# A graph network kernel: padding only the last edge tile, edge lists moved by ScalarE, early place loads, a store in pieces

**Profiler page.** The page is one execution under the profiler, slowest core; times in us unless marked ns, Lnnn a source line. Parts: engine busy times, 40 slices in busy tenths (PEclk is TensorE's granted clock), DMA queues, the critical chain, the costliest instruction groups (busy, mean ns, idle before and its releaser), DMA issues. The chain is left out here.

```text
span 4131.8 us, 261836 instructions
## 1 busy us (share of the span) xinstructions
PE 3744.7 (91%) x99855; PEld 3569.3 (86%) x99856; DVE 3573.3 (86%) x5783; ACT 2001.5 (48%) x5432; POOL 2755.2 (67%) x4756
## 2 busy tenths in 40 slices
PE   5888768888879999899998999999998999989998
PEld 4777668888769999899988999899996999989997
DVE  7999968888778888799987888799996888879998
ACT  4888868888721111466651111156663111136664
POOL 3756433333236666899984666699995566679998
PEclk8888889999989999999999999999999999999999
DMA  1010079999837777566646777666663677756665
GB/s 36 14 15 14 14 256 337 333 342 339 301 115 241 249 241 248 171 182 180 180 121 200 244 245 244 226 164 180 180 181 112 236 245 245 244 183 180 181 180 144
DMA packets 586269, 800.05 MB, mean 194 GB/s; under 512 B 126790, under 2 KB 528154, under 8 KB 586170
## 3 DMA queue, kind: packets, MB, share of 16 engines
q1 hardware_dynamic: 550106, 719.89, 55.8%
q0 software_dynamic: 36064, 78.85, 6.4%
HBM read 672.34 MB, written 126.04 MB: 193 GB/s over the span
## 5 line engine op out<-in xcount | busy, mean ns | idle before, releaser
L1338 PE MATMUL pre_ps<-rows_a,hot_ab 128*128 128x64 bf16 x21609 | 1296.6, 193 | 40.5 <-ACT rows_a L1435 23.2
L1563 POOL TENSOR_TENSOR message<-message 128x448 f32<-128x448 f32 x1029 | 1302.8, 1303 | 5.2 <-ACT message L1488 3.9
L1338 PE MATMUL pre_ps<-table,hot_ab 128*128 128x64 bf16 x21609 | 1295.7, 193 | 7.4 <-issue 7.4
L1338 PEld LDWEIGHTS pre_ps<-rows_a,hot_ab 128*128 128x128 fp8e4 x21609 | 1127.5, 98 | 66.9 <-issue 43.6
L1338 PEld LDWEIGHTS pre_ps<-table,hot_ab 128*128 128x128 fp8e4 x21609 | 1129.8, 98 | 9.8 <-issue 9.8
L1624 DVE TENSOR_TENSOR message<-message 128x448 f32<-128x448 f32 x1029 | 1004.1, 976 | 16.8 <-POOL message L1563 16.8
L1488 ACT ACTIVATE message<-pre_ps,mask 128x64 f32<-128x64 f32 x3087 | 745.3, 313 | 441.4 <-PE pre_ps L1385 416.6
L1612 DVE SCALAR_TENSOR_TENSOR message<-pre_ps,all_w 128x448 f32<-128x448 f32 x1029 | 642.5, 624 | 279.3 <-PE pre_ps L1338 197.8
L1385 PE MATMUL pre_ps<-table,hot_ab 128*128 128x64 bf16 x21609 | 805.1, 194 | 61.3 <-DVE message L1641 46.1
L1385 PEld LDWEIGHTS pre_ps<-table,hot_ab 128*128 128x128 fp8e4 x21609 | 756.8, 98 | 84.7 <-issue 77.2
L1595 DVE TENSOR_REDUCE logit<-message 128x7 f32<-128x448 f32 x1029 | 626.3, 609 | 0.0
(11 more groups left out here) (174 smaller groups left out, 5012.1 us busy)
## 6 DMA issues: line engine op xcount, KB each, us to landing
hot_ab<-hot_scratch SPq DMA_DIRECT2D x2058, 224.0 KB, 4.0
hot_scratch<-hot SPq DMA_DIRECT2D x343, 336.0 KB, 5.9
both<-hot_scratch SPq DMA_DIRECT2D x147, 784.0 KB, 5.1
places<-slots_scratch POOLq DMA_DIRECT2D x196, 224.0 KB, 6.4
places<-slots_scratch POOLq DMA_DIRECT2D x98, 336.0 KB, 7.2
slots_scratch<-bins SPq DMA_DIRECT2D x392, 16.0 KB, 1.4
out<-res SPq DMA_DIRECT2D x1, 1536.0 KB
raw<-in_src SPq DMA_DIRECT2D x1, 768.0 KB
```

Of the source, the lines that this page charges most:

```text
L1338: last = nc.tensor.matmul(pre_ps[g][:, j, :], hot[:, b, g, end, j * P:(j + 1) * P].bitcast(FP8), table, start=end + part == 0, stop=end == ...
L1563: pool.tensor_tensor(message[:, g, :, 1, :], message[:, g, :, 0, :], top[:, g, :, 0, :, 1], ALU.subtract).then_inc(s["rest_ready"], 1)
```

**Starting point.**

| | before |
|---|---|
| median of 3 runs | 4141.88 us |
| lowest, highest | 4132.85, 4142.33 us |
| profiled execution, its own time | 4133.5 us |
| its span | 4131.8 us |
| granted PE clock, mean | 0.964 of full speed |
| busy: PE, DVE, ACT, POOL | 91%, 86%, 48%, 67% |
| DMA | 800.05 MB, mean 194 GB/s |

**Computes.**

```python
h = relu(layernorm(x));  x = x + segment_sum(h[src], dst, 6250)
h = relu(layernorm(x));  y = out = h
for l in range(3):                       # row, col = src, dst
    f1 = relu(y[row] @ nb_W[l] + nb_b[l]);  f2 = relu(y[col] @ self_W[l] + self_b[l])
    a = relu(concat([f1, f2], 1) @ att1_W[l] + att1_b[l]) @ att2_W[l] + att2_b[l]
    mask = clip(sigmoid(a) * 1.5 - 0.45, 0, 1)
    s = clip((segment_sum(mask, row) + 1e-6) ** -0.5, 0, 10)
    y = segment_sum((mask * s[row] * s[col]) * y[col], row, 6250);  out = out + y
return x + out
```

**Modification.** In `load_inputs` only the last tile of each edge list is filled with the padding value, and the loads of the full tiles do not wait for it. ScalarE moves the turned lists out of PSUM where VectorE did. Two casts of the block numbers are dropped: the key is computed from the integers. The places of the first two rows of blocks are issued by GpSimd in the block of `first_table`; buffer and semaphores are allocated around both functions. In `store` the sum and the store go in four pieces.

```diff
@@ -256,10 +256,11 @@
         with phase(nc, "padded loaded rows_padded rows_loaded converted turned taken counted step", again=True) as (s, block):
             @block.sync
             def _(sp):
-                sp.wait_ge(s["padded"], 2)
                 for e, ends in enumerate((src, dst)):
                     sp.dma_start(raw[e][:, 0:full, :],
                                  ends[0:full * P * P].rearrange("(j q e) -> q j e", q=P, e=P)).then_inc(s["loaded"], 16)
+                sp.wait_ge(s["padded"], 2)
+                for e, ends in enumerate((src, dst)):
                     if chunks:
                         at = full * P * P
                         sp.dma_start(raw[e][0:chunks, full, :],
@@ -287,11 +288,21 @@
                 nc.tensor.matmul(turn_ps[0][0][0:1, 0, 0:k.NB], k.ones[:, 0:1], sooner_n[:, :], start=True, stop=True)\
                     .then_inc(s["counted"], 1)

+            @block.scalar
+            def _(act):
+                for e, ends in enumerate((k.srci, k.dsti)):
+                    act.wait_ge(s["turned"], e + 1)
+                    for i, t in enumerate(turn_ps[e]):
+                        z = min(4 * P, k.NT - i * 4 * P)
+                        move = nc.scalar.activation(ends[:, i * 4 * P:i * 4 * P + z],
+                                                    t[:, :, :].rearrange("p j q -> p (j q)")[:, 0:z], ACT.Copy)
+                    move.then_inc(s["taken"], 1)
+
             @block.vector
             def _(dve):
                 step = Chain(dve, s["step"])
                 for e in range(2):
-                    nc.vector.memset(raw[e][:, :, :], k.PAD).then_inc(s["padded"], 1)
+                    nc.vector.memset(raw[e][:, full:tiles, :], k.PAD).then_inc(s["padded"], 1)
                 nc.vector.memset(k.res[:, :], 0.0).then_inc(s["rows_padded"], 1)
                 dve.wait_ge(s["padded"], 2)
                 dve.wait_ge(s["loaded"], 16 * n_loads)
@@ -303,21 +314,12 @@
                                              first[:, :].unsqueeze(1).to_broadcast([P, k.NB, tiles]), ALU.is_gt))
                 nc.vector.tensor_reduce(sooner_n[:, :], sooner[:, :, :], X, ALU.add).then_inc(s["counted"], 1)
                 for e, ends in enumerate((k.srci, k.dsti)):
-                    dve.wait_ge(s["turned"], e + 1)
-                    for i, t in enumerate(turn_ps[e]):
-                        z = min(4 * P, k.NT - i * 4 * P)
-                        move = nc.vector.tensor_copy(ends[:, i * 4 * P:i * 4 * P + z],
-                                                     t[:, :, :].rearrange("p j q -> p (j q)")[:, 0:z])
-                    move.then_inc(s["taken"], 1)
                     dve.wait_ge(s["taken"], e + 1)
                     step(nc.vector.tensor_single_scalar(blk[e][:, :], ends[:, :], 7, ALU.logical_shift_right))
                     inner = raw_f[e][:, :, :].rearrange("p j q -> p (j q)")[:, 0:k.NT].bitcast(I32)
                     step(nc.vector.tensor_single_scalar(inner, ends[:, :], P - 1, ALU.bitwise_and))
                     step(nc.vector.tensor_scalar(k.place1[:, e, :], inner, 1.0, None, ALU.add))
-                step(nc.vector.tensor_copy(k.key[:, :], blk[0][:, :]))
-                block_d = raw_f[0][:, :, :].rearrange("p j q -> p (j q)")[:, 0:k.NT]
-                step(nc.vector.tensor_copy(block_d, blk[1][:, :]))
-                step(nc.vector.scalar_tensor_tensor(k.key[:, :], block_d, float(BLOCK_KEY), k.key[:, :], ALU.mult, ALU.add))
+                step(nc.vector.scalar_tensor_tensor(k.key[:, :], blk[1][:, :], float(BLOCK_KEY), blk[0][:, :], ALU.mult, ALU.add))
                 step(nc.vector.tensor_scalar(k.spill[:, :], k.srci[:, :], float(k.PAD), None, ALU.is_lt))
                 dve.wait_ge(s["counted"], 2)
                 step(nc.vector.tensor_scalar(starts_f[:, :], turn_ps[0][0][0:1, 0, 0:k.NB], -1.0, 0.0, ALU.add, ALU.max))
@@ -658,6 +660,12 @@
                 for i, (a, z) in enumerate(spans):
                     nc.tensor.matmul(col_ps[i][:, 0:z - a], k.ones[:, :], k.spill[:, a:z], start=True, stop=True)\
                         .then_inc(s["summed"], 1)
+
+            @block.gpsimd
+            def _(pool):
+                for h, r in ((1, 0), (0, 1)):
+                    for c in range(len(k.place_chunks)):
+                        load_places(pool, k, c, h, r)

             @block.scalar
             def _(act):
@@ -844,6 +852,34 @@
         do([tail[len(tail) - 1 + n - lag] if lag >= n else None for lag in range(lags)])

+@contextmanager
+def places_of_rows(nc, k):
+
+    k.place_chunks = [(a, min(a + 2, k.NG)) for a in range(0, k.NG - 1, 2)]
+    k.place_chunks[-1] = (k.place_chunks[-1][0], k.NG)
+    with ExitStack() as st:
+        k.places = st.enter_context(nc.sbuf_tensor("places", [P, 2, 2, k.NB * P], U8))
+        k.places_in = [[st.enter_context(nc.semaphore(f"places_in{c}_{h}")) for h in range(2)]
+                       for c in range(len(k.place_chunks))]
+        yield
+        handles = [h for pair in k.places_in for h in pair]
+        for numbers in runs_of(handles):
+            nc.gpsimd.dma_reset(numbers)
+            nc.gpsimd.sem_clear(numbers)
+        nc.all_engine_barrier()
+
+
+def load_places(pool, k, c, h, r):
+
+    a, z = k.place_chunks[c]
+    n = (z - a) * k.G * P
+    for e in range(2):
+        tile = k.slots_dram[:, bass.ds(r + e * k.HALF, 1), a * k.G:z * k.G, :]
+        pool.dma_start(k.places[:, h, e, a * k.G * P:z * k.G * P],
+                       tile.rearrange("o r c e -> o (r c e)").unsqueeze(1).to_broadcast([COPIES, P // COPIES, n]))\
+            .then_inc(k.places_in[c][h], 16)
+
+
 def build_and_sum(nc, k):

@@ -853,8 +889,7 @@
     NB, G, NG, D = k.NB, k.G, k.NG, k.D
     N_SUMS = NG + NG * ((NB - 1) // 2)
     WORDS = P // 4
-    chunks = [(a, min(a + 2, NG)) for a in range(0, NG - 1, 2)]
-    chunks[-1] = (chunks[-1][0], NG)
+    chunks = k.place_chunks
     chunk_of = [max(c for c, (a, z) in enumerate(chunks) if a <= g) for g in range(NG)]
     with ExitStack() as st:
         def sb(name, shape, dt):
@@ -863,34 +898,23 @@
         def ps(name, shape, dt=F32):
             return st.enter_context(nc.psum_tensor(name, shape, dt))

-        places = sb("places", [P, 2, 2, NB * P], U8)
+        places, places_in = k.places, k.places_in
         hot = sb("hot", [P, NG, 4, G * P], U8)
         counts = sb("counts", [P, 2, G, P], BF16)
         rows = sb("rows", [P, 2, PARTS * D], BF16)
         word_ps = [ps(f"word_ps{i}", [P, 2, G, WORDS]) for i in range(2)]
         cnt_ps = [ps(f"cnt_ps{i}", [P, 8, P]) for i in range(2)]
         sum_ps = [ps(f"l0_ps{i}", [P, G, D]) for i in range(2)]
-        sems = " ".join([f"stored{g}" for g in range(NG)] + [f"places_in{c}_{h}" for c in range(len(chunks)) for h in range(2)])
+        sems = " ".join([f"stored{g}" for g in range(NG)])
         with phase(nc, "passed hotT turned hot_ready counted counts_ready "
                        "rows_ready summed added step " + sems, again=True) as (s, block):
             stored = [s[f"stored{g}"] for g in range(NG)]
-            places_in = [[s[f"places_in{c}_{h}"] for h in range(2)] for c in range(len(chunks))]

             @block.gpsimd
             def _(pool):
                 def load(c, h, r):
-                    a, z = chunks[c]
-                    for e in range(2):
-                        tile = k.slots_dram[:, bass.ds(r + e * k.HALF, 1), a * G:z * G, :]
-                        n = (z - a) * G * P
-                        pool.dma_start(places[:, h, e, a * G * P:z * G * P],
-                                       tile.rearrange("o r c e -> o (r c e)").unsqueeze(1).to_broadcast([COPIES, P // COPIES, n]))\
-                            .then_inc(places_in[c][h], 16)
-
-                for c in range(len(chunks)):
-                    load(c, 1, 0)
-                for c in range(len(chunks)):
-                    load(c, 0, 1)
+                    load_places(pool, k, c, h, r)
+
                 for c, (a, z) in enumerate(chunks):
                     wait_count(pool, s, s["hotT"], z)
                     load(c, 1, 2)
@@ -1015,10 +1039,6 @@
                             do(n)
                 each_unit(dve, k, 4, step)
                 dve.wait_ge(s["added"], N_SUMS + 1)
-            taken = s
-        for numbers in runs_of([h for n, h in taken.items() if n.startswith("places_in")]):
-            nc.gpsimd.dma_reset(numbers)
-        nc.all_engine_barrier()

 def keep_busy(nc, k, into, times):
@@ -1659,19 +1679,26 @@
 def store(nc, k, out):

     whole = k.N // P
+    quarter = -(-k.NB // 4)
+    pieces = [(a, min(a + quarter, k.NB)) for a in range(0, k.NB, quarter)]
+    part_block = k.N > whole * P
     with phase(nc, "stored summed", again=True) as (s, block):
         @block.vector
         def _(dve):
-            dve.tensor_tensor(k.res[:, :], k.res[:, :], k.cur[:, :], ALU.add).then_inc(s["summed"], 1)
+            for a, z in pieces:
```

(21 more changed lines are left out.)

**Estimate beforehand.** It took the kernel to be serial at three places, so savings there come off the end: 7.1 us at the start, 7.5 between stages, 2.5 at the end, 17 of 4141.9 us; 4124 us, 8 in 10 between 4111 and 4136.

**Effect.** The edit hardly moved the run time (-0.46%).

| | before | after |
|---|---|---|
| median, five runs each | 4139.59 us | 4119.51 us |
| lowest, highest | 4131.24, 4142.33 us | 4116.67, 4124.00 us |
| profiled execution, its own time | 4133.5 us | 4124.0 us |
| its span | 4131.8 us | 4122.3 us |
| granted PE clock, mean | 0.964 | 0.966 |

The ratio of after to before is 0.9954, 95% interval 0.994 to 0.9967: 20.1 us less by the medians. The two profiled executions lie only 9.5 us apart, because that of before is on the low side of its runs and that of after is the slowest of its five.

The account below looks back on a forecast made before the run.

Parts of the forecast that it names:

- The start: In loading the edge lists: earlier loads, moves given to ScalarE and dropped casts take 7.1 us off.
- Filling only the last tile and not waiting for it: At the kernel's start: loads go at about 5.4 us instead of 8.79 us, 3.4 us off.
- The moves to ScalarE and the two dropped casts: In VectorE's chain at the start: 1.98 + 1.96 us less, 0.2 us back for handoffs.
- The early fetch: Between normalisation and first sum: twelve place loads issued early fit beside the normalisation; in all 7.5 us off.
- the first compare would no longer wait: At the start of the first sum: loads issued beside the normalisation bring it about 5.5 us forward.
- The second part: In the first sum, its DMA engines 98% busy: megabytes moved ahead of it give 2 us more.
- The end: In the last sum and store: in quarters the first piece leaves about 2.5 us sooner, 2.5 us off.
- The strongest way to the other side: First sum, paced by its DMA, gives back the whole head start: 9.6 us left, 4132 us; within 0.3%, chance 0.33.

Follow-up runs that it names:

- second comparison: The whole change, unedited, measured again against the kernel before: 4124.28 us against 4135.76 us, ratio 0.9972 (0.9960 to 0.9983).

**Why the prediction was right in its time and wrong in one of its terms.**

The forecast was 4124 us, within 4111 to 4136 us, from a sum of 17 us off the 4141.9 us that before had taken (which gives 4124.8 us, rounded down). Measured were 4119.51 us, 20.1 us under before, and in a second comparison 4124.28 us, 11.5 us under before. The main cause of the gain is the start of the kernel: with the changed loading of the edge lists alone, and all else as before, the kernel was 7.6 us faster (4128.15 against 4135.76 us), and its normalisation began 8.8 us sooner (500.27 against 509.07 us; 8.5 us sooner with the whole change, at 500.53 us). The store in pieces adds 2.4 us by its rows; no kernel had it alone. The early fetch of places adds nothing that the times can tell: alone it gave 0.5 us (4132.52 against 4133.06 us, ratio 0.9998, 0.9989 to 1.0007).

**The start, forecast 7.1 us, is 8.5 us in the trace.** Filling only the last tile and not waiting for it was counted as 3.4 us. VectorE's first cast came 3.77 us sooner (13.59 against 17.36 us). The moves to ScalarE and the two dropped casts were counted as 3.74 us. VectorE's chain from the first cast to the start positions went from 19.69 to 15.34 us, 4.35 us less: the second move and the two casts left it whole, ScalarE's first move took 1.66 us where 1.98 us was assumed, and the handoffs cost less than the 0.2 us set aside. No run tried these edits one by one; these are the sizes of their rows. Another 0.42 us went between this stage and the sorting (2.50 to 2.08 us); ScalarE's table load moved there from 37.96 to 5.17 us, but whether it is the reason was not tried. The mechanism was right, the size a fifth too small. The Trainium skill, "ScalarE: Activation LUTs", section "What ACT_TABLE_LOAD costs", gives about 1283 ns for such a load; the trace agrees, with 1.28 us.

**The early fetch, forecast 7.5 us, is the step that failed.** It had two parts. The first was that the first compare would no longer wait, 5.5 us. The places of the first row, which the first compares read, had landed by 511.6 us, before VectorE was done at 514.40 us. But GpSimd drains at the end of its block, and the drain lasts until all its loads have landed: the last one landed at 517.7 us, and the drain, 34 ns in before, took 12.08 us, to 518.3 us. All engines leave the block together, so VectorE went on at 518.64 us. The 5.97 us between were 4.24 us after: 1.7 us gained. The prediction asked whether GpSimd would have issued the loads in time (7.38 us, it had) and did not ask when they would have landed, and who waits for that. With six of the twelve loads there, those of the first row, and the other six at the start of the sum, the drain ended at 512.4 us, before VectorE did, and the first compare came 0.63 us behind VectorE's last operation. That kernel took 4116.52 us, 5.7 us under the one with the new start and store and no early loads (4122.22 us); with 5 and 9 runs this is a rough figure. So the 5.5 us at the first compare were there to be had, with half the loads (6.82 us went to 0.63 us in the traces of these two), though a later wait of 2.2 us came with it, for places whose loads were issued behind the other six.

The second part was 2 us for bytes moved ahead of a stage that keeps the DMA engines 98% busy. Once the stage runs, nothing of it is in the traces. Windows of it, of before and then of after:

```profile
620.00:1120.00 500.00, 437.79 (x12366) 412.58 (x12363) 404.35 (x442) 403.83 (x631) 181.16 (x245) 1.00 0.98 336
```

```profile
620.00:1120.00 500.00, 437.75 (x12362) 412.51 (x12359) 404.53 (x442) 403.65 (x632) 179.88 (x243) 1.00 0.97 334
```

In all seven traces compares 40 to 340 took 509.8 to 509.9 us, whatever had been loaded ahead. The waits of after in the same window (engine, what waited, on whom: us in total, times, longest) show engines waiting for each other in a fixed round, and none waiting for places to land; the longest of ScalarE and the longest of VectorE:

```profile
ACT hot L996 <- PE word_ps L954: 96.2, 168, 0.8
DVE res L1034 <- PE l_ps L978: 95.5, 147, 0.8
```

The share of the DMA engines was high without being what set the pace. What the bytes moved ahead did take away lies at the stage's start: two later waits of VectorE for places, 1.35 and 1.03 us in before, are gone in after. But the first 40 compares, in which they lay, still took 87.63 us, against 85.16 us before: TensorE's pauses for new code, described at the end, came to 19 us there, against 12 us in before.

**The end, forecast 2.5 us, is 2.4 us** (13.38 to 10.99 us from the start of the last sum).

**The strongest way to the other side**, a head start given back in the first sum, is what happened to the early fetch, though not by the DMA's pace: most of its gain at the first compare never arose, because of the drain. It did not reach the start's gain.

The sum, 17 us, lies between the two comparisons (20.1 and 11.5 us). That it came out near the first was luck: the early fetch was sized far too large, and a high median of before and a start sized too small made up for it. The parts by rows are 8.5 us at the start, 2.4 us at the end and 1.7 us before the first compare, 12.6 us, close to the second comparison. In the first, before ran high: its median was 4139.59 us over five runs, against 4133.06 and 4135.76 us over 19 and 17 runs later. What makes runs of one kernel differ by 10 us was not settled; from trace to trace the time varies in the first 40 compares of the sum (80.9 to 88.6 us) and in the layers (2979.1 to 2988.2 us).

**What to carry to other kernels.**

Before moving a GpSimd load into an earlier stage to hide it, ask when it lands, not when it is issued: if the stage ends in a drain and a barrier, the landing of the last load becomes part of that stage for every engine. Move only as much as lands before the busiest engine is done. Here the first compare came 0.63 us behind VectorE's last operation with half the loads moved, and 4.24 to 5.29 us behind it with all of them. And a serial start with one engine waiting and another filling is worth more than its share of the span suggests: 8.5 of the 12.6 us that the rows show came from the first 40 us.

**What the runs showed of the hardware.**

```profile
549.86 0.64 PE L954 MATMUL l_ps<-rows,counts 128*128 128x64 bf16 x9 [2.25 <-issue]
...
556.59 0.52 PE L954 MATMUL l_ps<-rows,counts 128*128 128x64 bf16 x12 [0.57 <-issue]
...
568.82 1.13 PE L954 MATMUL l_ps<-rows,counts 128*128 128x64 bf16 x19 [2.79 <-issue]
...
581.75 0.19 PE L930 MATMUL word_ps<-pack,hot 128*128 128x32 bf16 x1 [2.40 <-issue]
...
601.51 0.28 PE L954 MATMUL l_ps<-rows,counts 128*128 128x64 bf16 x4 [1.56 <-issue]
```

```profile
539.33 0.53 PE L978 MATMUL l_ps<-rows,counts 128*128 128x64 bf16 x9 [4.18 <-issue]
...
545.84 0.52 PE L978 MATMUL l_ps<-rows,counts 128*128 128x64 bf16 x12 [1.10 <-issue]
...
557.81 0.71 PE L978 MATMUL l_ps<-rows,counts 128*128 128x64 bf16 x19 [2.53 <-issue]
...
571.42 0.19 PE L954 MATMUL word_ps<-pack,hot 128*128 128x32 bf16 x1 [0.76 <-issue]
...
592.37 0.28 PE L978 MATMUL l_ps<-rows,counts 128*128 128x64 bf16 x4 [2.66 <-issue]
```

The tails of 9, 12 and 19 `l_ps` matmuls, of the first `word_ps` matmul, and the last 4 are the same in both. Neighbouring stops are three units of 42 matmuls less 3 or so apart, so some 123 matmuls with as many weight loads, about 250 instructions. They end at 599 us in after (counting a last pause of 0.31 us), when the loop's body has run once; then some 300 compares pass with one pause of 0.2 us. Each stop took 0.2 to 4.5 us, from trace to trace differently, and in some traces one or another of these places has none, at DMA shares of 0.7 to 0.9.

The DMA records of after show what is loaded meanwhile. Its queues from 525 to 600 us (queue, kind: packets, MB, share of 16 engines):

```profile
q1 hardware_dynamic: 4723, 11.28, 40.3%
q0 software_dynamic: 3393, 7.32, 37.7%
q8 instruction: 11, 0.18, 1.2%
q14 instruction: 3, 0.02, 0.1%
```

The 11 packets of kind instruction on queue 8 have 16,384 bytes each. One of them ends 1.2 to 1.7 us before TensorE goes on after each of the ten stops: the one that begins at 537.09 us takes 0.98 us, and TensorE goes on at 539.33 us. The same holds for the seven stops of before. From 700 to 1100 us the queue moves nothing, and TensorE has no such stop. So the stops are waits for new code to arrive beside the data; that the traffic of the data makes them long was not tried. The Trainium skill, "Runtime: NRT & Kernel Launch", section "Instruction fetch mechanics", says that an engine's instruction memory is refilled by DMA in blocks of 256 instructions and that crossing a block is mostly hidden. The spacing agrees with 256, near which the 246 matmuls and weight loads lie; the hiding holds here only for some of the blocks, as the ten stops of after between 530 and 599 us, five of which are shown, add up to 19 us.
